# Edge sort of a four-layer graph network: layer 1's sums beside the counting, records in a second part

**Profile.** The page is one execution under the profiler, slowest core; times in us unless marked ns, Lnnn a source line. Parts: engine busy times, 40 slices in busy tenths (PEclk is TensorE's granted clock), DMA queues, the critical chain, the costliest instruction groups (busy, mean ns, idle before and its releaser), DMA issues. The chain is left out here.

```text
span 13878.7 us, 173280 instructions
## 1 busy us (share of the span) xinstructions
PE 7331.7 (53%) x38142; PEld 6026.1 (43%) x38142; DVE 6271.9 (45%) x18525; ACT 2433.4 (18%) x6921; POOL 9308.0 (67%) x8457
## 2 busy tenths in 40 slices
PE   3655555555555555236666644111111737888885
PEld 2444444444444444236666632111111425555553
DVE  5744444444444444235555542222222844555563
ACT  0011111111111111011111110000000513444442
POOL 0288888888888888457777752777776026777774
PEclk9999999999999999855555555555555968999998
DMA  1133333333333333243333321444444925666663
GB/s 57 23 57 59 57 59 57 59 57 59 57 59 57 59 57 59 31 110 100 100 100 100 98 75 50 102 101 101 102 101 95 302 94 152 177 175 177 180 185 98
DMA packets 1534368, 1317.40 MB, mean 95 GB/s; under 512 B 916579, under 2 KB 1085240, under 8 KB 1531906
## 3 DMA queue, kind: packets, MB, share of 16 engines
q1 hardware_dynamic: 937682, 754.87, 19.2%
q0 software_dynamic: 451200, 297.17, 16.7%
q10 hardware_dynamic: 145440, 264.83, 5.2%
HBM read 789.19 MB, written 526.79 MB: 95 GB/s over the span
## 5 line engine op out<-in xcount | busy, mean ns | idle before, releaser
L655 POOL DMA_INDIRECT agg_part<-sums,row x1616 | 2533.4, 1568 | 1078.0 <-ACT rec L502 586.1
L547 PE MATMUL picks<-hist_now,pick 104*128 104x64 f32 x3232 | 1091.0, 441 | 1996.1 <-ACT hist_now L507 1977.2
L1936 POOL DMA_INDIRECT l_q<-node_wide,l_idx x1616 | 1679.8, 1039 | 548.5 <-issue 459.0
L1009 POOL DMA_INDIRECT l_q<-normed_rows,l_idx x1616 | 1645.1, 1018 | 575.8 <-issue 492.2
L1491 POOL DMA_INDIRECT l_q<-node_rows,l_idx x1616 | 1524.7, 944 | 579.6 <-issue 535.2
L658 POOL DMA_INDIRECT records<-rec,place x1616 | 1576.6, 976 | 492.6 <-issue 492.6
L547 PEld LDWEIGHTS picks<-hist_now,pick 104*128 104x128 f32 x3232 | 829.0, 317 | 2182.7 <-ACT hist_now L507 2163.6
L1505 PE MATMUL l_qt<-ident,l_q 128*128 128x128 f32 x808 | 224.4, 433 | 1771.6 <-DMA l_q<-node_rows,l_idx 1771.6
L614 DVE CUSTOM_DVE_ANT_0 junk<-picks,shot_lo 128x64 f32<-128x64 f32 x1616 | 266.1, 221 | 1562.9 <-PE picks L547 1562.9
L1505 PEld LDWEIGHTS l_qt<-ident,l_q 128*128 128x128 f32 x808 | 144.5, 217 | 1851.3 <-issue 1851.3
L1551 DVE TENSOR_TENSOR_SCAN l_a<-l_fm,l_a,l_vt 128x512 f32<-128x512 f32 x202 | 258.5, 1280 | 1510.1 <-PE l_vt L1505 1510.1
(11 more groups left out here) (345 smaller groups left out, 17723.6 us busy)
## 6 DMA issues: line engine op xcount, KB each, us to landing
src_wide<-row_zeros SPq DMA_DIRECT2D x404, 256.0 KB
l_vr<-src_rows SPq DMA_DIRECT2D x404, 256.0 KB, 3.3
l_vr<-src_wide SPq DMA_DIRECT2D x404, 256.0 KB
seg_wide<-l_ob ACTq DMA_DIRECT2D x404, 256.0 KB, 2.1
src_rows<-row_zeros SPq DMA_DIRECT2D x404, 128.0 KB
l_marks<-same_as_before SPq DMA_DIRECT2D x404, 128.0 KB, 3.1
seg_rows<-l_ob ACTq DMA_DIRECT2D x202, 256.0 KB, 2.1
l_fm<-same_as_before SPq DMA_DIRECT2D x202, 256.0 KB
```

What stands on the lines that cost most here:

```text
L547: t.matmul(picks[:, k * LO:(k + 1) * LO], pick[s][:, k * P:(k + 1) * P], table[k % 2][:, :], start=True, stop=True).then_inc(S["picked"], 1)
L655: nc.gpsimd.indirect_dma_start(c.agg_parts[n], bass.IndirectOffsetOnAxis(row[s][:, k:k + 1], 0), sums[s][:, k, :], None, compute_op=ALU.ad ...
L1009: nc.gpsimd.indirect_dma_start(q[g.s][:, k, h * (D + 1):(h + 1) * (D + 1)], None, c.normed_rows[h], bass.IndirectOffsetOnAxis(idx[g.s // 2 ...
L1936: nc.gpsimd.indirect_dma_start(q[g.s][:, k, :], None, c.node_wide, bass.IndirectOffsetOnAxis(idx[g.s // 2][:, g.s2 * T + k:g.s2 * T + k + ...
```

**Starting point.**

| what | value |
|---|---|
| median of 3 runs | 13925.66 us (13925.21 to 13928.99) |
| profiled execution, its own time | 13880.71 us |
| its span | 13878.7 us |
| TensorE busy | 7331.7 us (53%) |
| VectorE busy | 6271.9 us (45%) |
| ScalarE busy | 2433.4 us (18%) |
| GpSimd busy | 9308.0 us (67%) |
| adds to the tables, L655 | 1616, 1568 ns of issue each |
| records, L658 | 1616, 976 ns of issue each |

**Task.**

```python
edge_index = jnp.stack([src, dst])
h = relu(layernorm(x)); x = x + L0(h, edge_index, edge_weight, edge_weight_n2)
#   Wh = h @ W + b; cosine of Wh[row], Wh[col]; segment_sum(... * Wh[col], row)
h = relu(layernorm(x)); x = x + L1(h, edge_index, edge_attr_64)
#   agg = segment_sum(e, receiver) / max(counts, 1), receiver = edge_index[1]; three matmuls
h = relu(layernorm(x)); x = x + L2(h, src, dst)
#   segment_max(... , edge_row)
h = relu(layernorm(x)); x = x + L3(h, edge_index, edge_weight, edge_attr_16)
#   segment_sum(m_ij, row)
```

**Change tried.** Partition p now holds the 1,611 edges from 1,611 p on (128 x 1,611, and 42 edges more in a last column), so a unit is four columns of that layout, 403 units in all. The tables become four instead of eight. The node part of layer 0 runs at the start, while ScalarE's queue loads edges and zeroes tables. `count_and_aggregate` counts all 403 units and sums layer 1's attributes for 269 of them, and fills the row tables with zeros. `place_edges` then sends the records of all units, with the sums of the remaining 134 units, one after every three units of records. Placing the node rows and unpacking the records share one block.

```diff
-TABLES = 8
+TABLES = 4
+ROWS = E // P
+LASTP = E - P * ROWS
+CT = ROWS + 1
+SU = CT // T
+AG = SU // 3
+AU = 2 * AG + 1
...
+def rows_of_unit(table, u, full=T):
+    return table[0:P * ROWS, :].rearrange("(p r) d -> p r d", p=P)[:, bass.ds(u * T, full), :]
...
+def count_and_aggregate(c, KF, KB, start):
...
+        @block.sync
+            def fill(i, units):
+                for table, w in ((c.src_rows, D), (c.src_wide, HID)):
+                    size = units * UE * w // P
+                    sp.dma_start(table[bass.ds(i * 3 * UE, units * UE), :].rearrange("(p k) d -> p (k d)", p=P),
+                                 c.zeros[:, 0:size]).then_inc(S["rows_zero"], 16)
...
+        @block.vector
+            def body(i):
+                for s in range(2):
+                    unit(At(i, s, 2))
+                    hots(At(i, s, 3))
+                hots(At(i, 2, 3))
...
+        @block.gpsimd
+            def unit(g):
+                pool.wait_ge(S["sums_copied"], g.n + 1)
+                pool.wait_ge(S["row_made"], g.n + 1)
+                if g.late(1):
+                    for k in range(T):
+                        pool.wait_ge(tables_out[k], 16 * g.n)
+                waited(pool, S["pool_waited"])
+                for k in range(T):
+                    nc.gpsimd.indirect_dma_start(
+                        c.agg_parts[k], bass.IndirectOffsetOnAxis(row[g.s][:, k:k + 1], 0), sums[g.s][:, k, :],
+                        None, compute_op=ALU.add).then_inc(tables_out[k], 16)
...
+def place_edges(c, KF, KB, start):
...
+        @block.vector
+            def body(i):
+                for s in range(3):
+                    r = At(i, s, 3)
+                    ready(r + 1)
+                    settle(r)
+                    if s == 1:
+                        unit(i)
...
+        @block.tensor
+            def look_up(r):
+                pe.wait_ge(S["pick_made"], r.n + 1)
+                if r.late(1):
+                    pe.wait_ge(S["picks_read"], r.n)
+                for k in range(T):
+                    pe.wait_ge(S["hist_copied"], T * r.n + k + 1)
+                    t.matmul(h, hot_hi[r.s][:, k, :], hot_lo[r.s][:, k, :], start=False, stop=True,
+                             skip_group_check=True).then_inc(S["added"], 1)
+                    t.matmul(picks[:, k * LO:(k + 1) * LO], pick[r.s][:, k * P:(k + 1) * P],
+                             table[k % 2][:, :], start=True, stop=True).then_inc(S["picked"], 1)
...
+        @block.gpsimd
+            def send(r):
+                pool.wait_ge(S["place_made"], r.n + 1)
+                pool.wait_ge(S["rec_filled"], r.n + 1)
+                pool.wait_ge(S[f"rec_in{r.s}"], ...)
+                for k in range(T):
+                    nc.gpsimd.indirect_dma_start(
+                        c.records, bass.IndirectOffsetOnAxis(place[r.s][:, k:k + 1], 0), rec[r.s][:, k, :],
+                        None).then_inc(S[f"rec_out{r.s}"], 16)
+            def add(i):
+                pool.wait_ge(S["sums_copied"], i + 1)
+                pool.wait_ge(S["row_made"], i + 1)
+                if used(i):
+                    for k in range(T):
+                        pool.wait_ge(tables_out[k], before + 16 * i)
...
+            def body(i):
+                for s in range(3):
+                    send(At(i, s, 3))
+                add(i)
...
+                    with own_semaphores(c):
+                        layer0_nodes(c, nodes, ins[7], ins[8], ins[10], ins[11])
+                        lay_edges(c, KF, KB)
+                with own_semaphores(c):
+                    count_and_aggregate(c, KF, KB, start)
+                with own_semaphores(c):
+                    place_edges(c, KF, KB, start)
             with own_semaphores(c):
-                lay_edges(c, KF, KB)
-                count_edges(c, KB, start)
-            with own_semaphores(c):
-                sort_and_aggregate(c, KF, KB, start)
-        with own_semaphores(c):
-            layer0(c, ins[7], ins[8], ins[10], ins[11])
+                layer0(c, nodes)
```

More of the change, by code:

```diff
@@ L152, in make_constants @@
     c.last_pair = sb("last_pair", [P, NJ], I32)
[L153 to L159, removed]
+    c.ramp = sb("ramp", [P, P], I32)
+    c.ramp_p = sb("ramp_p", [P, 1], I32)
+    c.ramp_n = sb("ramp_n", [P, NJ], I32)
+def make_constants(c):
+    nc = c.nc
+    ramp, ramp_p, ramp_n = c.ramp, c.ramp_p, c.ramp_n
+    made, step, x_in = (c.sem(n) for n in ("const_made", "const_step", "x_loaded"))
+    with nc.Block() as block:
         @block.gpsimd
@@ L273, in _ @@
             st = Steps(dve, step)
[L274 to L292, removed]
@@ L293, in _ @@
-            dve.wait_ge(acts, 3)
[L294 to L301, removed]
-    nc = c.nc
-    made, free, counted, step, moved, pre = (
-        c.sem(n) for n in ("hot_made", "hot_free", "all_counted", "count_step", "count_moved", "rows_before"))
+            dve.wait_ge(c.edges_in, 16 * 8)
@@ new lines, in _ @@
+            dve.wait_ge(loaded, 16)
+            st.run(v.tensor_scalar(z[:, :], c.raw_w[1][:, :], dc[:, 0:1], dc[:, 1:2], ALU.mult, ALU.add))
+            for f, node, raw in ((0, src, c.raw_i[0]), (2, dst, c.raw_i[1])):
+                v.tensor_copy(node, raw[:, :])
+                st.run(v.tensor_scalar(ti[:, :], raw[:, :], LO - 1, None, ALU.bitwise_and))
+                v.tensor_copy(KB[:, f + 1, :], ti[:, :])
+                st.run(v.tensor_tensor(KB[:, f, :], node, ti[:, :], ALU.subtract))
@@ new lines, in _, with __init__, __add__, __sub__ @@
+            dve.wait_ge(acts, 3)
+            st.run(v.scalar_tensor_tensor(z[:, :], z[:, :], 0.0, a[:, :], ALU.max, ALU.add))
+            st.run(v.tensor_tensor(z[:, :], z[:, :], c.raw_w[0][:, :], ALU.mult))
+            st.run(v.tensor_tensor(b[:, :], src, dst, ALU.not_equal))
+            v.tensor_tensor(coupling, z[:, :], b[:, :], ALU.mult)
+            v.tensor_scalar(weight, c.raw_w[0][:, :], 0.2, None, ALU.mult)
+class At:
+    def __init__(self, q, s, m):
+        self.q, self.s, self.m, self.n = q, s, m, m * q + s
+    def __add__(self, d):
+        return At(self.q + (self.s + d) // self.m, (self.s + d) % self.m, self.m)
+    def __sub__(self, d):
+        return self + -d
+    def late(self, d):
+        return not isinstance(self.q, int) or self.n >= d
@@ L315, in count_edges @@
         rows = sb("rows", [HI, 1])
[L316 to L319, removed]
+        end, n0, n1, high = (sb("node_" + n, [P, NJ]) for n in ("end", "n0", "n1", "high"))
+        dst_row, total = ([local.enter_context(nc.psum_tensor(f"ag_{n}{s}", [P, 512], F32)) for s in range(2)]
+                          for n in ("dst_row", "total"))
@@ L320, in count_edges, with last_unit, unit_of, _ @@
+        hist, before = (local.enter_context(nc.psum_tensor("ag_" + n, [P, 512], F32)) for n in ("hist", "before"))
         block = local.enter_context(nc.Block())
+        def last_unit(g):
+            return isinstance(g.q, int) and g.n == AU - 1
+        def unit_of(g):
+            return SU - 1 if last_unit(g) else g.n
+        @block.sync
+        def _(sp):
+            def fill(i, units):
[5 more added lines that the diff above has]
+                for s in range(2):
+                    g = At(i, s, 2)
+                    if g.late(2):
+                        sp.wait_ge(S["summed"], g.n - 1)
+                    else:
+                        sp.wait_ge(S["begun"], 1)
+                    waited(sp, S["sync_waited"])
+                    sp.dma_start(attr[s][:, :, 0:D], rows_of_unit(c.edge_attr_64, g.n))\
+                      .then_inc(S[f"attr_in{s}"], 16)
+                fill(i, 3)
+            body(0)
+            with sp.Fori(1, AG) as i:
+                body(i)
+            sp.wait_ge(S["summed"], AU - 2)
+            sp.dma_start(attr[0][:, 0:T - 1, 0:D], rows_of_unit(c.edge_attr_64, SU - 1, T - 1))\
+              .then_inc(S["attr_in0"], 16)
+            sp.dma_start(attr[0][0:LASTP, T - 1, 0:D], c.edge_attr_64[P * ROWS:E, :]).then_inc(S["attr_in0"], 16)
+            fill(AG, UNITS - 3 * AG)
+            sp.wait_ge(S["many_made"], 1)
+            sp.dma_start(c.count_dram.rearrange("(h l) -> h l", l=LO), many[:, :]).then_inc(S["moved"], 16)
+            sp.wait_ge(S["many_made"], 2)
+            sp.dma_start(c.start_dram.rearrange("(h l) -> h l", l=LO), start[:, :]).then_inc(S["moved"], 16)
+            sp.wait_ge(S["moved"], 32)
+            sp.dma_start(c.off[:, :], c.start_dram.rearrange("(p j) -> p j", p=P)).then_inc(S["moved"], 16)
+            sp.dma_start(c.cnt[:, :], c.count_dram.rearrange("(p j) -> p j", p=P)).then_inc(S["moved"], 16)
+            sp.wait_ge(S["rows_zero"], 32 * (AG + 1))
@@ new lines, in _, with stage, give @@
+        @block.scalar
+        def _(act):
+            a = nc.scalar
+            def stage(g):
+                if g.late(2):
+                    act.wait_ge(S["dst_up"], g.n - 1)
+                a.copy(kb[g.s][:, :, :], KB[:, 2:4, tiles(unit_of(g))]).then_inc(S["staged"], 1)
```

(266 more changed lines are left out.)

546 lines of the change are left out of this document (233 added, 313 removed).

**Outcome.** Run time went up by 0.69%.

The kernel became slower by less than one per cent: 14025.72 us (median of 4 runs, 14013.3 to 14032.35) against 13925.43 us, a ratio of 1.0069 with a 95% interval of [1.0054, 1.0084]. The forecast was 13,790 us, and this lies outside its range.

The account below looks back on a forecast made before the run. GpSimd's issue work was taken to bound the kernel where the change acts; 667 us gained, less 490 for waits on landed adds and 45 for pipeline starts and end of counting, about 130 less: 13,790 us, range 13,650 to 13,970.

Parts of the forecast that it names:

- the size of that wait: First part: with four tables, adds wait for the unit before to land; 9.3 us a unit instead of 7.48, 490 us lost.
- How soon GpSimd goes on: First part: about 0.2 us after a 3.2 us landing, so a unit alone costs 9.0 us.
- The fills: First part: larger zero fills beside the adds raise a unit from 9.0 to 9.3 us.
- The rival's number: First part: scattered rows and fills delay landings; 10.4 us a unit, 300 us more, about 14,090 us; chance of slower 0.16.
- The counting left the path: Counting stage: 269 units of adds run beside the counting, whose 365 us leave the path.
- The start with the node stage in it: Start: node stage beside the edge loads takes 180 us for what took 208 + 129, a gain of 157.
- Placing and unpacking in one block: End of layer 0's edge stages: unpacking hides behind the placing of rows, a gain of 75 us.
- Reading four tables less: Layer 1: reading four tables instead of eight saves about 40 us.
- The second part: Three units of records and one of adds fill 22.8 us of GpSimd; lookups on TensorE and VectorE stay under that.
- 667 us without the wait: Whole kernel: sum of the forecast gains, 667 us, before the waits and pipeline starts are taken off.
- 45 for starting two pipelines: Both parts: two pipelines to start and the end of the counting cost about 45 us.
- less 30: GpSimd's issue work: 403 units of 12.6 us, left almost whole, about 30 us less.

**Why the prediction was wrong.**

**The main cause.** The kernel is slower because, in the first part, GpSimd issues a unit's four adds only after all four adds of the unit before have landed, and stands idle meanwhile for 819 us. With the wait moved to each add, for its own table alone, the kernel took 13296.7 us, 4.4% less than the kernel before and 729 us less than the changed kernel, and the idle time was 7.3 us. With eight tables taken in turn instead of four it took 13340.6 us. An add's predecessor at its own table was issued four issues earlier, about 7.5 us. With the wait moved, an add landed 3.2 us after its issue in the median and 6.5 at most, so that a wait for the predecessor is over before it is asked. The last of the four predecessors, though, was issued just before.

**What failed is the size of that wait.** The prediction named it and gave a unit of the first part 9.3 us, 1.8 more than its issues, 490 us in all. It took 2766.5 / 269 = 10.28 us, 2.8 more than the issues, 753 us in all. The 263 us between turn the forecast gain of 130 us into a loss. The mechanism was right; two pieces of its size were too small:

- How soon GpSimd goes on. 0.2 us were taken between the landing and the next add. In the trace VectorE, which waits for the same landing, starts 0.76 us before GpSimd's next add (1515.20 and 1515.96 us; 0.77 us one unit later). A unit free of fills takes 9.62 us where 9.0 were forecast: 0.62 x 269 = 167 us, most of them from this. The landing had been read off VectorE, which goes on sooner than the engine that would have to wait. What GpSimd does in that time stays open.
- The fills. 0.3 us a unit were allowed. With the fills moved to the second part, the waiting fell by 174 us, 0.65 us a unit: about 90 us more than allowed. A fill of three units (384 KB and 768 KB) goes out once in two units. In the units read in the trace it was issued just ahead of the unit's last add, whose landing is the one waited for, and that landing came 4.5 us after the issue and not 3.3.

**The rival's number held, its reasons only in part.** The prediction's way to the other side was a unit of adds of 10.4 us and a kernel of 14,090 us; measured were 10.28 us and 14,026 us. It named two reasons, scattered rows and the fills. The rows had no part in it: with all adds of the first part sent to spare rows that lie side by side, the waiting was 824 us. The fills account for about 90 us of the 263. The larger piece, GpSimd's late start after a landing, was not among its reasons; that the rival came this close is in part luck.

**What was right.** The counting left the path: 365 us. The start with the node stage in it takes 166 us to the first add, where 180 were forecast for what took 208 + 129. Placing and unpacking in one block win 70 us, with 75 forecast. Reading four tables less wins 24 us (49.2 to 25.5), with 40 forecast. The second part takes 22.99 us for three units of records and one of adds, with 22.8 forecast; GpSimd issues there without a gap, and its issues fill the time. With the idle time taken away the sum comes out near the forecast: 667 us without the wait, less 45 for starting two pipelines, is 622, and 620 us were measured (13296.7 against the 13917.2 that the kernel before took beside it). That it comes this near is partly chance. Up to layer 0's edges the profiled executions differ by 557 us, where 582 of the 622 were forecast: the two parts and the gap between them took 5149.6 us with the moved wait, 40 more than the sort before, where 15 more were forecast (45 for the starts, less 30). The reading of the tables gives 24 more, and the remaining 40 or so lie in stages whose code is the same.

**Two rules that bear on it.** The Trainium skill, "DMA: Bandwidth & Descriptors", section "Rules for kernel authors", says that an accumulating DMA reads its destination and writes it later with nothing that holds the bytes in between, so that a second one on the same bytes has to wait for the first one's semaphore. By that rule the wait may be moved or given more tables, not dropped; no run here dropped it. The same page of the Trainium skill, section "Queues, rings and completion order", says that each DMA engine takes turns between its queues by whole packets. What the runs show fits it, but not the turns themselves: a landing took 4.5 us with a fill of SyncE just ahead and 3.3 without, and with the fills gone the units read in the trace took 9.6 us each.

**What to carry to other kernels.**

Before a wait is given to the engine that sets the pace, look at which of the DMAs it names was issued last: a wait for a whole group costs the landing of its last member each time (819 us here), while a wait at each issue for its own predecessor cost next to nothing (7.3 us) where the group took longer to issue (7.5 us) than one DMA to land (6.5 us at most). Price such a wait by the waiting engine's own next start, not by the landing that another engine saw. A bulk transfer that costs nothing beside an engine that only issues (3070 us with the fills and without) can still cost time beside one that waits for landings (174 us).

**What the runs showed that was not expected.**

The granted clock of TensorE in the second part was 0.50, 1.2 GHz, in the changed kernel and in three of the four kernels of the experiments, and 1.00, 2.4 GHz, in the one with eight tables. From the first record to the last the part took 3077 us in the changed kernel and 3070 us in all four others. In the changed kernel it was still 1.00 in the 19 us between the parts, in which TensorE was busy for 8.6 us, and 0.55 in the mean of the first 148 us of the second part, in which it was busy for 97 us. The level made no difference to the part's time. It is tempting to say that GpSimd, which sets the pace there, hid it. But TensorE's own busy time was the same too, 1945.9 us at 0.50 in the changed kernel and 1947.0 us at 1.00 with eight tables, so these runs do not show what the lower level costs (the profile models the ends of matmuls).

With the idle time gone, the issue of an add became longer, 1610 ns in the mean against 1560, with single ones of 1.8 us and more; 1076 x 0.05 = 54 us of what the moved wait gave back went there. The median stayed at 1560 ns. The cause stays open.
